# Softmax totals of the wide attention kept in the scores' PSUM bank instead of SBUF

## The chip, the cores and the metric

The kernel runs on all 8 cores of one Trainium2 chip, each with its own share of the batch and without any exchange between cores. The metric is the time on the device in microseconds (us) of the slowest core. The kernel before takes 234.1 us, the median of 3 runs (233.99 to 234.94).

## The reference, cut to what matters

Two models of two attentions and one MLP each stand behind one another. x is (32, 64, 256), the context has the same shape; each core holds 4 sequences of 64 tokens (256 tokens). Layer norm, attention and MLP are all added to the running x. The part that is touched is the attention of the second model, run twice (its "wide" layers), with 16 heads of 128 channels and one extra key and value per head (`bias_k`, `bias_v`), so that the softmax runs over 65 keys:

```
qh = (q_in @ wq + bq).reshape(b, q_len, H, K)
kh = concatenate([(kv_in @ wk + bk).reshape(b, t, H, K), bias_k], axis=1)
vh = concatenate([(kv_in @ wv + bv).reshape(b, t, H, K), bias_v], axis=1)
logits  = einsum('bhqk,bthk->bhqt', qh, kh) / sqrt(K)      # K = 128, H = 16
weights = softmax(logits, axis=-1)                         # over 65 keys
ctx     = einsum('bhqt,bthk->bqhk', weights, vh)
x = x + ctx @ wo + bo
```

## The kernel before, in words

The program is a list of steps (`STEPS`), and each engine walks that same list and does its own part of every step; semaphores (`Signal`) join the parts. What stands in the list, and in which order, is written out by hand in strings and small tables, so the order on each engine's queue is fixed.

Matrix products are made at nearly full fp32 accuracy from pairs of rounded halves: every weight unit of 128 x 1024 arrives by DMA in `stage`, ScalarE (ACT) rounds it into `ring_hi` (line 511), and GpSimd (POOL) subtracts that from the raw weights into `ring_lo` (line 467). Five of the units have their `ring_lo` made by VectorE (DVE, line 641). Three matmuls per product then follow on TensorE (line 254).

A wide layer treats 8 pairs of heads; pair g (0 to 15 over both layers) is what this text calls group g. The steps of a group are:

- Q and K, V: the projections (TensorE into a `fill` bank, ACT or DVE copies them out).
- S: TensorE writes the scores of 4 sequences into one of two PSUM banks `S` (line 966): 128 partitions, 4 x 65 columns, of the 512 of the bank. DVE takes the negated maximum into a spare column of the SBUF tile `e` (line 748) and adds it to the scores (line 750), the result in `e`; ACT raises it (line 572).
- N: on DVE alone, three instructions in a row: the total of `e` over the keys (line 754, four numbers per partition), its reciprocal (line 756), and the probabilities as `e` times the reciprocal (line 758).
- T: TensorE transposes the probabilities into the bank `PT` (line 976), ACT copies them into `blocks` (line 581).
- PV: TensorE multiplies by the values into `C` (line 987), ACT rounds the result into `ctxT_hi` (line 587), DVE makes `ctxT_lo` (line 765).
- out: TensorE adds the pair's part of the output projection into `acc`.

In the steady part of a wide layer TensorE's order is T(g-1), S(g), a projection Q, PV(g-2), out(g-3), T(g), S(g+1), and so on. DVE's is S(g), N(g), PV(g-2), where DVE must have ended N(g) before TensorE can begin T(g). Bank `S` of group g is that of group g-2, so the scores of g must wait until nobody needs what g-2 left there: this is what `scores_free` says (in line 822 the signal `shifted`, given by line 750). POOL works on `ring_lo` whenever ACT has given it a `ring_hi`.

Of the kernel before, what the change touches and what calls it, by code (L numbers as in the profile page):

```python
# [23 lines left out]
ALU = mybir.AluOpType  # L24
# [234 lines left out]
def build(nc, dram, out):  # L259
    with ExitStack() as ctx:  # L260
# [50 lines left out]
        q = [sb(f"q_{n}", [P, 2, T]) for n in range(Q_SLOTS)]  # L311
        e = [sb(f"e_{n}", [P, B, KEYS]) for n in range(2)]
        probs = [sb(f"probs_{n}", [P, B * SEQ]) for n in range(2)]
        total = [sb(f"total_{n}", [P, B]) for n in range(2)]

        fill_bank = [bank(f"fill_{n}") for n in range(FILL_BANKS)]
        S = [bank(f"S_{n}") for n in range(2)]
# [77 lines left out]
        def by_key(st):  # L395

            return s_bank(st)[:, 0:B * KEYS].rearrange("p (b n) -> p b n", n=KEYS)

        def by_seq(ap):
            return ap.rearrange("p (b n) -> p b n", n=SEQ)  # L400
# [201 lines left out]
        def _(dve):  # L602
# [20 lines left out]
            def step(st):  # L623
# [71 lines left out]
                elif kind == "S0":  # L695
                    w, j = key
                    dve.wait_ge(S_full.sem, S_full.after(st))
                    t = j % NT

                    mask = masks[:, 0:SEQ].unsqueeze(1).to_broadcast([P, 2, SEQ]) if w == SELF else by_seq(masks[:, SEQ + t * P:SEQ + (t + 1) * P])  # L700
                    s = s_bank(st)[:, :]
                    dve.tensor_tensor(s.rearrange("p (i b n) -> p b i n", b=2, n=SEQ), s.rearrange("p (i b n) -> p b i n", b=2, n=SEQ),
                                      mask.unsqueeze(2).to_broadcast([P, 2, HEAD_GROUPS, SEQ]), ALU.mult).then_inc(scaled.sem, 1)
                    dve.wait_ge(scaled.sem, scaled.after(st))
                    dve.tensor_tensor(quad(s, w), quad(s, w), masks_of(masked, w, t), ALU.add).then_inc(mask_added.sem, 1)
                elif kind == "E0":
                    w, j = key
                    of = ("S0", w, j)
                    dve.wait_ge(mask_added.sem, mask_added.after(of))
                    s = by_seq(s_bank(of)[:, :])  # L710
                    dve.tensor_reduce(peak0[:, j, :], s, AX.X, ALU.max, negate=True).then_inc(peaked.sem, 1)
                    if (w, j) in SHIFTED_BY_DVE:
                        dve.wait_ge(peaked.sem, peaked.after(of))
                        dve.tensor_tensor(by_seq(scores[j][:, :]), s, peak0[:, j, :].unsqueeze(2)
                                          .to_broadcast([P, 2 * HEAD_GROUPS, SEQ]), ALU.add).then_inc(shifted0.sem, 1)
                elif kind == "O0":
                    w, j = key
                    o = C[:, 0:2 * B * VW].rearrange("p (g n) -> p g n", n=VW)
                    dve.wait_ge(O_full.sem, O_full.after(st))
                    dve.reciprocal(o[:, :, VW - 1], o[:, :, VW - 1]).then_inc(total0_done.sem, 1)  # L720
                    dve.wait_ge(total0_done.sem, total0_done.after(st))

                    dve.tensor_tensor(part0[:, :, :], o[:, :, VW - 1:VW].to_broadcast([P, 2 * B, 2]),
                                      const("half").unsqueeze(1).to_broadcast([P, 2 * B, 2]), ALU.mult).then_inc(part0_done.sem, 1)
                    dve.wait_ge(part0_done.sem, part0_done.after(st))
                    part, t = divmod(j, NT)
                    dve.tensor_tensor(heads[:, part, 2 * t:2 * t + 2, :].rearrange("p b (i e n) -> p (b i) e n", e=2, n=HD0),
                                      o[:, :, 0:2 * HD0].rearrange("p g (e n) -> p g e n", e=2),
                                      part0[:, :, :].unsqueeze(3).to_broadcast([P, 2 * B, 2, HD0]), ALU.mult).then_inc(heads_done.sem, 1)
                elif kind == "ctx0":  # L730
                    dve.wait_ge(ctx_hi.sem, ctx_hi.after(st))
                    dve.tensor_tensor(ctxT[0][1][:, key[1], :], filled(st)[:, 0:T], ctxT[0][0][:, key[1], :].bitcast(F32), ALU.subtract)\
                        .then_inc(ctx_lo.sem, 1)
                elif kind == "V":
                    g = key[0]
                    chunk = g // BV_CHUNK
                    bias = bv_rel[chunk % 2][:, g % BV_CHUNK * 2 * HD1:(g % BV_CHUNK + 1) * 2 * HD1]
                    if g % BV_CHUNK == 0:
                        dve.wait_ge(bv_rel_loaded[chunk % 2], (chunk // 2 + 1) * DMA)
                    dve.wait_ge(full.sem, full.after(st))  # L740
                    dve.tensor_tensor(v[g % KV_SLOTS][:, :, :], filled(st)[:, :].rearrange("p (t n) -> p t n", t=NT),
                                      bias.unsqueeze(1).to_broadcast([P, NT, 2 * HD1]), ALU.add).then_inc(dve_took.sem, 1)
                elif kind == "S":

                    i = key[0] % 2
                    s = by_key(st)
                    dve.wait_ge(S_full.sem, S_full.after(st))
                    dve.tensor_reduce(e[i][:, :, SEQ], s, AX.X, ALU.max, negate=True).then_inc(peak_done.sem, 1)
                    dve.wait_ge(peak_done.sem, peak_done.after(st))
                    dve.tensor_tensor(e[i][:, :, 0:SEQ], s[:, :, 0:SEQ], e[i][:, :, SEQ:KEYS].to_broadcast([P, B, SEQ]), ALU.add).then_inc(shifted.sem, 1)  # L750
                elif kind == "N":
                    i = key[0] % 2
                    dve.wait_ge(raised.sem, raised.after(("S", key[0])))
                    dve.tensor_reduce(total[i][:, :], e[i][:, :, :], AX.X, ALU.add).then_inc(summed.sem, 1)
                    dve.wait_ge(summed.sem, summed.after(st))
                    dve.reciprocal(total[i][:, :], total[i][:, :]).then_inc(total_done.sem, 1)
                    dve.wait_ge(total_done.sem, total_done.after(st))
                    dve.tensor_tensor(by_seq(probs[i][:, :]), e[i][:, :, 0:SEQ], total[i][:, :].unsqueeze(2).to_broadcast([P, B, SEQ]),  # L758
                                      ALU.mult).then_inc(probs_done.sem, 1)
                elif kind == "PV":  # L760
                    g = key[0]

                    dve.wait_ge(ctx_hi.sem, ctx_hi.after(st + (1,)))
                    for odd in range(2):
                        dve.scalar_tensor_tensor(ctxT[g % CTX_SLOTS][1][:, odd, :], C[:, odd * T:(odd + 1) * T], col("xv1", 2 * g + odd),  # L765
                                                 ctxT[g % CTX_SLOTS][0][:, odd, :].bitcast(F32), ALU.add, ALU.subtract).then_inc(ctx_lo.sem, 1)
                elif kind == "up":
                    m, f = key
                    both = slice(2 * f, 2 * f + 2)
                    dve.wait_ge(gelu_done.sem, gelu_done.after(st))  # L770
                    g32 = filled(st)[:, :].rearrange("p (i n) -> p i n", i=2)
                    dve.tensor_copy(gT[0][:, both, :], g32).then_inc(g_hi.sem, 1)
                    dve.wait_ge(g_hi.sem, g_hi.after(st))
                    dve.tensor_tensor(gT[1][:, both, :], g32, gT[0][:, both, :].bitcast(F32), ALU.subtract).then_inc(g_lo.sem, 1)
                elif kind == "add":
                    dve.wait_ge(bias_done.sem, bias_done.after(("z", key[0])))
                    dve.wait_ge(acc_full.sem, acc_full.after(st))

                    def add(t):
                        dve.tensor_tensor(x[:, t, :], acc[:, t * D:(t + 1) * D], x[:, t, :], ALU.add).then_inc(x_added.sem, 1)  # L780

                    if key[0] + 1 < len(BIASES):
                        moments(key[0] + 1, add)
                    else:
                        for t in range(NT):
                            add(t)
                    if key[0] == 1:
                        for n in range(2):
                            last = dve.memset(S[n][:, 0:B * KEYS].rearrange("p (b n) -> p b n", n=KEYS)[:, :, SEQ], 0.0)
                        last.then_inc(set_up.sem, 1)  # L790
# [6 lines left out]
        def _(pe):  # L797
# [17 lines left out]
            def scores_free(st):  # L815
# [2 lines left out]
                if n < 2:  # L818
                    return
                before = SCORES[n - 2]  # L820
                done = shifted if before[0] == "S" else shifted0 if before in shifted0.place else None
                if done is not None:
                    pe.wait_ge(done.sem, done.after(before))
                else:
                    pe.wait_ge(raised0.sem, raised0.after(("E0",) + before[1:]))

# [289 lines left out]
```

## Time and profile before

| | before |
|---|---|
| median of 3 runs | 234.1 us (233.99 to 234.94) |
| the profiled execution, whole | 233.11 us |
| its span, first to last instruction of the slowest core | 231.2 us |
| spans of the 8 cores | 226.9 to 231.2 us |
| TensorE matmul busy | 203.9 us, 88% |
| VectorE busy | 144.0 us, 62% |
| ScalarE busy | 137.1 us, 59% |
| GpSimd busy | 112.3 us, 49% |

The busy times are those of one core over its span. The profiled execution took 1.91 us more than its span, which lies ahead of the first and behind the last instruction. In the rows further down a start is in us from the beginning of the span, "PEld" is TensorE's loading of weights, which runs beside its matmuls, and in square brackets stands the idle time of the engine just before the row, and who ended it.

### The profile page before, as it was taken

To read this page: it belongs to the slowest core of one execution; us is meant where nothing else is said; L and a number is where in the kernel's file an instruction comes from. 1 tells how busy PE (TensorE), PEld (TensorE's weight loads), DVE (VectorE), ACT (ScalarE), POOL (GpSimd) and SP (SyncE) were. 2 spreads that over 40 slices of the span, in tenths; PEclk is the share of its full clock that TensorE was granted. 3 is DMA by queue.
4 is the path that set the end of the run, shared out by engine and by line. 5 is a ranking of instruction groups with operands and counts; after the bars stand their busy time and mean duration, and the time that the engine had idled before them with its cause. 6 is when DMAs were issued, how large, how long until landed. Compare 5 with 4: busy or idle time off the path is not lost.

```text
span 231.2 us, 4357 instructions; the slowest of 8 cores (226.9 to 231.2 us)
## 1 busy us (share of the span) xinstructions
PE 203.9 (88%) x1709; PEld 192.4 (83%) x1709; DVE 144.0 (62%) x312; ACT 137.1 (59%) x274; POOL 112.3 (49%) x65
## 2 busy tenths in 40 slices
PE   0776967998998989996999999995999999989994
PEld 0775867998978989995899999994999998878893
DVE  3186945556889666898257565538266667645572
ACT  2356277544676738942669787694436978642730
POOL 3257466923440675599005553478920258046600
PEclk9979996799999999998899999999799999999999
DMA  3994996200862272978402335214750241000001
GB/s 103 209 319 110 210 359 215 92 3 0 229 227 91 94 186 86 240 214 222 146 3 63 121 95 181 84 44 147 191 174 10 84 112 72 1 3 0 1 3 45
DMA packets 8437, 27.70 MB, mean 120 GB/s; under 512 B 928, under 2 KB 2144, under 8 KB 8416
## 3 DMA queue, kind: packets, MB, share of 16 engines
q1 hardware_dynamic: 8368, 27.39, 40.4%
q8 instruction: 14, 0.23, 0.5%
q14 instruction: 7, 0.06, 0.1%
q10 hardware_dynamic: 48, 0.02, 0.0%
HBM read 27.13 MB, written 0.28 MB: 119 GB/s over the span
## 4 chain that ended last, share of the span: by engine, by line
PE 56%; DVE 13%; ACT 10%; DMA 9%; POOL 6%; issue 3%; SPq 1%; DVEq 0%; ACTq 0%
PE fill L254 28%; PE acc L254 11%; DMA stage<-in_w_units 8%; PE C L987 5%; ACT ring_hi L511 4%; POOL ring_lo L467 4%; PE S L966 3%; DVE z L648 3%; DVE probs L758 2%; PE C L920 2%; PE fill L928 2%; POOL rstd L477 2%; PE PT L976 2%; DVE x_sb L780 2%; ACT scores L551 1%
## 5 line engine op out<-in xcount | busy, mean ns | idle before, releaser
L467 POOL TENSOR_TENSOR ring_lo<-stage,ring_hi 128x1024 fp32r<-128x1024 f32 x39 | 94.5, 2437 | 91.5 <-ACT ring_hi L511 91.5
L511 ACT ACTIVATE ring_hi<-stage 128x1024 fp32r<-128x1024 f32 x44 | 45.7, 1058 | 11.7 <-DMA stage<-in_w_units 11.6
L254 PE MATMUL fill<-hT_hi,ring_hi 128*128 128x256 f32 x108 | 33.9, 317 | 3.1 <-POOL ring_lo L467 2.5
L254 PE MATMUL fill<-hT_hi,ring_lo 128*128 128x256 f32 x108 | 32.0, 299 | 0.0
L254 PE MATMUL fill<-hT_lo,ring_hi 128*128 128x256 f32 x108 | 29.4, 296 | 0.1
L254 PEld LDWEIGHTS fill<-hT_hi,ring_hi 128*128 128x128 f32 x108 | 22.4, 208 | 4.7 <-POOL ring_lo L467 2.7
L567 ACT ACTIVATE kT<-fill,bk_rel 128x256 f32<-128x256 f32 x32 | 13.4, 472 | 20.4 <-PE fill L254 20.4
L765 DVE SCALAR_TENSOR_TENSOR ctxT_lo<-C,small_sb,ctxT_hi 128x256 fp32r<-128x256 f32 x32 | 14.0, 479 | 17.2 <-ACT ctxT_hi L587 17.1
L254 PEld LDWEIGHTS fill<-hT_hi,ring_lo 128*128 128x128 f32 x108 | 22.5, 209 | 0.0
L254 PE MATMUL fill<-c_hi,ring_hi 128*128 128x256 f32 x68 | 20.5, 301 | 1.8 <-issue 1.5
L254 PEld LDWEIGHTS fill<-hT_lo,ring_hi 128*128 128x128 f32 x108 | 21.0, 206 | 0.5 <-DVE hT_lo L664 0.3
L254 PE MATMUL fill<-ring_hi,c_hi 128*128 128x256 f32 x68 | 21.0, 308 | 0.0
L254 PE MATMUL acc<-ring_hi,ctxT_hi 128*128 128x256 f32 x72 | 20.0, 300 | 0.0
L254 PE MATMUL fill<-ring_hi,c_lo 128*128 128x256 f32 x68 | 19.8, 291 | 0.0
L254 PE MATMUL fill<-ring_lo,c_hi 128*128 128x256 f32 x68 | 19.8, 290 | 0.0
L254 PE MATMUL fill<-c_hi,ring_lo 128*128 128x256 f32 x68 | 19.7, 290 | 0.0
L254 PE MATMUL fill<-c_lo,ring_hi 128*128 128x256 f32 x68 | 19.7, 290 | 0.0
L254 PE MATMUL acc<-ring_lo,ctxT_hi 128*128 128x256 f32 x72 | 18.8, 282 | 0.0
L987 PE MATMUL C<-blocks,v 128*128 128x128 f32 x128 | 17.2, 277 | 1.2 <-ACT blocks L581 1.1
L567 ACT ACTIVATE q<-fill,small_sb 128x256 f32<-128x256 f32 x32 | 13.4, 471 | 6.9 <-PE fill L254 6.7
L987 PEld LDWEIGHTS C<-blocks,v 128*128 128x128 f32 x128 | 15.6, 191 | 1.8 <-ACT blocks L581 1.8
L581 ACT ACTIVATE blocks<-PT 64x256 f32<-64x256 f32 x32 | 12.1, 377 | 6.9 <-PE PT L976 6.6
(97 smaller groups left out, 497.4 us busy)
## 6 DMA issues: line engine op xcount, KB each, us to landing
stage<-in_w_units SPq DMA_DIRECT2D x44, 512.0 KB, 5.3
bv_rel<-bv_scratch SPq DMA_DIRECT2D x4, 512.0 KB, 7.0
rows_sb<-in_rows SPq DMA_DIRECT2D x1, 896.0 KB, 11.3
x_sb<-in_x SPq DMA_DIRECT2D x1, 256.0 KB, 3.0
heads<-in_cT SPq DMA_DIRECT2D x1, 256.0 KB, 11.5
out<-x_sb SPq DMA_DIRECT2D x2, 128.0 KB, 1.8
small_sb<-in_small SPq DMA_DIRECT2D x1, 188.0 KB, 3.9
masks<-in_masks SPq DMA_DIRECT2D x1, 160.0 KB, 11.1
```

What stands on the lines that cost most here:

```text
L254: done = pe.matmul(out, weights(a, part), moving(b, part), start=(first and n == 0), stop=(last and n == len(products) - 1))
L467: pool.tensor_tensor(lo[:, :], raw(key[0])[:, :], hi[:, :].bitcast(F32), ALU.subtract).then_inc(unit_lo[False].sem, 1)
L477: pool.tensor_tensor(rstd[:, t:t + 1], rstd[:, t:t + 1], power[:, t:t + 1], ALU.pow).then_inc(rstd_done.sem, 1)
L511: act.activation(unit(u)[0][:, :], raw(u)[:, :], ACT.Copy).then_inc(unit_hi.sem, 1)
L567: last = act.activation(dst[:, odd, :], filled(st)[:, odd * T:(odd + 1) * T], ACT.Identity, bias=bias)
L581: last = act.activation(blocks[g % 2][part, :, :, part].rearrange("p e t q -> p t e q"), pt[part, :, :, :], ACT.Copy)
L648: dve.tensor_scalar(z[:, t, :], x[:, t, :], mv[:, t, 0:1], rstd[:, t:t + 1], ALU.subtract, ALU.mult)\
L758: dve.tensor_tensor(by_seq(probs[i][:, :]), e[i][:, :, 0:SEQ], total[i][:, :].unsqueeze(2).to_broadcast([P, B, SEQ]), ALU.mult).then_inc(p ...
L765: dve.scalar_tensor_tensor(ctxT[g % CTX_SLOTS][1][:, odd, :], C[:, odd * T:(odd + 1) * T], col("xv1", 2 * g + odd), ctxT[g % CTX_SLOTS][0] ...
L780: dve.tensor_tensor(x[:, t, :], acc[:, t * D:(t + 1) * D], x[:, t, :], ALU.add).then_inc(x_added.sem, 1)
L966: last = pe.matmul(by_key(st)[odd * SEQ:(odd + 1) * SEQ, b, 0:SEQ], q[g % Q_SLOTS][:, odd, tok], kT[g % KV_SLOTS][:, odd, tok], start=True ...
L987: last = pe.matmul(C[:, first:first + P], v[g % KV_SLOTS][:, t, odd * HD1:(odd + 1) * HD1], blocks[g % 2][:, odd, t, :], start=True, stop= ...
```

## The change

The SBUF tile `total` goes. The totals of group g are now written into the last four columns (508 to 511) of the bank `S` that holds the scores of that group (which fill columns 0 to 259), inverted there, and read from there by the multiplication. So the reduction now reads SBUF and writes PSUM, the reciprocal reads and writes PSUM, and the multiplication reads `e` from SBUF and the reciprocals from PSUM, where it read both from SBUF before. The last use of a bank is now the multiplication of group g-2, and TensorE's wait before the scores of g is for `probs_done` instead of `shifted`.

No instruction is added, removed or moved on any engine. On DVE, group 10's part reads before:

```order
L754 TENSOR_REDUCE total<-e 128x4 [waits raised]
L756 RECIPROCAL total<-total 128x4 [waits summed]
L758 TENSOR_TENSOR probs<-e,total 128x256 [waits total_done]
```

and now:

```order
L758 TENSOR_REDUCE S<-e 128x4 [waits raised]
L760 RECIPROCAL S<-S 128x4 [waits summed]
L762 TENSOR_TENSOR probs<-e,S 128x256 [waits total_done]
```

The three stand in the same place between the same neighbours in all 16 groups, and only their operands differ. On TensorE, at the scores of a group in the steady part of a wide layer, the queue reads before:

```order
L976 MATMUL PT<-small_sb,probs 128x128 [waits T_taken,probs_done]
L976 MATMUL PT<-small_sb,probs 128x128
L966 MATMUL S<-kT,q 64x64 [waits shifted,act_took]
L966 MATMUL S<-kT,q 64x64 x7
```

and now:

```order
L981 MATMUL PT<-small_sb,probs 128x128 [waits T_taken,probs_done]
L981 MATMUL PT<-small_sb,probs 128x128
L971 MATMUL S<-kT,q 64x64 [waits probs_done,act_took]
L971 MATMUL S<-kT,q 64x64 x7
```

Only the name of the awaited signal changed, at 14 places. The transposes of group g-2, which stand ahead of the scores of g in the same queue, have waited for that same count of `probs_done` already.

```diff
@@ build
-        total = [sb(f"total_{n}", [P, B]) for n in range(2)]
...
+        def total_of(g):
+
+            return s_bank(("S", g))[:, BANK - B:BANK]
...
                 elif kind == "N":
                     i = key[0] % 2
+                    total = total_of(key[0])
                     dve.wait_ge(raised.sem, raised.after(("S", key[0])))
-                    dve.tensor_reduce(total[i][:, :], e[i][:, :, :], AX.X, ALU.add).then_inc(summed.sem, 1)
+                    dve.tensor_reduce(total, e[i][:, :, :], AX.X, ALU.add).then_inc(summed.sem, 1)
                     dve.wait_ge(summed.sem, summed.after(st))
-                    dve.reciprocal(total[i][:, :], total[i][:, :]).then_inc(total_done.sem, 1)
+                    dve.reciprocal(total, total).then_inc(total_done.sem, 1)
                     dve.wait_ge(total_done.sem, total_done.after(st))
-                    dve.tensor_tensor(by_seq(probs[i][:, :]), e[i][:, :, 0:SEQ], total[i][:, :].unsqueeze(2).to_broadcast([P, B, SEQ]),
+                    dve.tensor_tensor(by_seq(probs[i][:, :]), e[i][:, :, 0:SEQ], total.unsqueeze(2).to_broadcast([P, B, SEQ]),
                                       ALU.mult).then_inc(probs_done.sem, 1)
...
                 before = SCORES[n - 2]
-                done = shifted if before[0] == "S" else shifted0 if before in shifted0.place else None
-                if done is not None:
-                    pe.wait_ge(done.sem, done.after(before))
+                if before[0] == "S":
+                    pe.wait_ge(probs_done.sem, probs_done.after(("N", before[1])))
+                elif before in shifted0.place:
+                    pe.wait_ge(shifted0.sem, shifted0.after(before))
                 else:
                     pe.wait_ge(raised0.sem, raised0.after(("E0",) + before[1:]))
```

## Rows read from the trace of the kernel before

**Rows 1.** Groups of DVE instructions: busy us, mean ns of one, then idle before.

```profile
L758 DVE TENSOR_TENSOR probs<-e,total 128x256 f32<-128x256 f32 x16 | 10.4, 651 | 0.6
L748 DVE TENSOR_REDUCE e<-S 128x4 f32<-128x260 f32 x16 | 6.9, 429 | 14.0 <-PE S L966 13.9
L750 DVE TENSOR_TENSOR e<-S,e 128x256 f32<-128x256 f32 x16 | 6.8, 425 | 0.6
L754 DVE TENSOR_REDUCE total<-e 128x4 f32<-128x260 f32 x16 | 6.8, 424 | 7.2 <-ACT e L572 7.1
L659 DVE TENSOR_SCALAR fill<-fill,small_sb 128x256 f32<-128x256 f32 x12 | 6.6, 552 | 6.9 <-PE fill L868 4.4 <-ACT hT_hi L522 2.4
L756 DVE RECIPROCAL total<-total 128x4 f32<-128x4 f32 x16 | 2.9, 178 | 0.6
L720 DVE RECIPROCAL C<-C 128x8 f32<-128x8 f32 x8 | 1.7, 211 | 1.9 <-PE C L920 1.7
```

**Rows 2.** DVE in order of time: start us, us of one, instruction, idle before.

```profile
124.34 0.82 DVE L758 TENSOR_TENSOR probs<-e,total 128x256 f32<-128x256 f32 x1
...
157.91 0.41 DVE L648 TENSOR_SCALAR z<-x_sb,mv,rstd 128x256 f32<-128x256 f32 x1
...
170.62 0.43 DVE L758 TENSOR_TENSOR probs<-e,total 128x256 f32<-128x256 f32 x1
...
184.56 1.73 DVE L758 TENSOR_TENSOR probs<-e,total 128x256 f32<-128x256 f32 x1
...
192.70 0.43 DVE L750 TENSOR_TENSOR e<-S,e 128x256 f32<-128x256 f32 x1
193.83 0.42 DVE L754 TENSOR_REDUCE total<-e 128x4 f32<-128x260 f32 x1 [0.70 <-ACT e L572]
194.28 0.18 DVE L756 RECIPROCAL total<-total 128x4 f32<-128x4 f32 x1
194.50 2.35 DVE L758 TENSOR_TENSOR probs<-e,total 128x256 f32<-128x256 f32 x1
...
204.84 0.42 DVE L758 TENSOR_TENSOR probs<-e,total 128x256 f32<-128x256 f32 x1
```

**Rows 3.** POOL in order of time, same columns.

```profile
122.50 2.37 POOL L467 TENSOR_TENSOR ring_lo<-stage,ring_hi 128x1024 fp32r<-128x1024 f32 x1 [12.37 <-ACT ring_hi L511]
...
183.62 2.38 POOL L467 TENSOR_TENSOR ring_lo<-stage,ring_hi 128x1024 fp32r<-128x1024 f32 x1 [14.28 <-ACT ring_hi L511]
...
191.83 4.74 POOL L467 TENSOR_TENSOR ring_lo<-stage,ring_hi 128x1024 fp32r<-128x1024 f32 x2 [2.73 <-ACT ring_hi L511]
```

**Rows 4.** Weight loads of TensorE around six of the transposes, same columns.

```profile
125.20 0.31 PEld L254 LDWEIGHTS acc<-ring_hi,ctxT_lo 128*128 128x128 f32 x2
...
125.45 0.24 PEld L976 LDWEIGHTS PT<-small_sb,probs 128*128 128x128 f32 x2
...
171.33 0.24 PEld L976 LDWEIGHTS PT<-small_sb,probs 128*128 128x128 f32 x2
...
175.00 0.20 PEld L976 LDWEIGHTS PT<-small_sb,probs 128*128 128x128 f32 x2 [0.25 <-DVE probs L758]
...
185.70 0.31 PEld L254 LDWEIGHTS acc<-ring_hi,ctxT_lo 128*128 128x128 f32 x2
...
186.34 0.20 PEld L976 LDWEIGHTS PT<-small_sb,probs 128*128 128x128 f32 x2 [0.33 <-DVE probs L758]
...
195.62 0.31 PEld L254 LDWEIGHTS acc<-ring_hi,ctxT_lo 128*128 128x128 f32 x2
196.90 0.20 PEld L976 LDWEIGHTS PT<-small_sb,probs 128*128 128x128 f32 x2 [0.96 <-DVE probs L758]
...
205.33 0.24 PEld L976 LDWEIGHTS PT<-small_sb,probs 128*128 128x128 f32 x2
```

**Rows 5.** ACT behind the transposes of group 11, in order of time, same columns.

```profile
186.82 0.77 ACT L581 ACTIVATE blocks<-PT 64x256 f32<-64x256 f32 x2 [0.20 <-PE PT L976]
...
189.07 0.84 ACT L567 ACTIVATE q<-fill,small_sb 128x256 f32<-128x256 f32 x2 [0.28 <-PE fill L254]
```

## The prediction

> **What bounds the kernel now.** I read the page first: TensorE has matmuls under way for 203.9 of 231.2 us, so a change on VectorE (DVE) can only give what TensorE waits for DVE, and can only cost where DVE's delay reaches TensorE. Next came the groups of DVE instructions, because all that changes are three of them. The multiplication at line 758 stands out: it means 651 ns, while the same-sized tensor_tensor at line 750 means 425 ns [rows 1]. The order of time says why: of the 16 multiplications 13 take 0.42 to 0.43 us, as those of groups 8 and 15 do, and three take 0.82, 1.73 and 2.35 us (groups 2, 11 and 13) [rows 2]. The sum fits: 13 x 0.425 + 4.90 = 10.4 us, what the group shows [rows 1].
>
> The three long ones all begin while GpSimd (POOL) is inside a subtraction at line 467, and all end 0.28 to 0.29 us behind that instruction's end: 124.34 + 0.82 = 125.16 against 122.50 + 2.37 = 124.87; 184.56 + 1.73 = 186.29 against 183.62 + 2.38 = 186.00; 194.50 + 2.35 = 196.85 against 191.83 + 4.74 = 196.57, where the multiplication waits for the second of two subtractions in a row [rows 2, 3]. The DVE instructions right ahead are not held: with POOL busy from 191.83 to 196.57, line 750 at 192.70 takes 0.43 us, line 754 takes 0.42 and line 756 takes 0.18 [rows 2, 3]. Line 750 reads one operand in PSUM and one in SBUF, the other two read SBUF only once. So what is held is the form with two SBUF operands, and nothing else in this chain.
>
> The Trainium skill, page "SBUF — State Buffer", section "Who interferes with whom", says that a DVE instruction with two SBUF inputs and a GpSimd instruction that reads SBUF exclude one another for the whole instruction. By that rule the new multiplication is free of POOL, and the trace agrees at 192.70 (0.43 us).
>
> **What the stalls cost.** TensorE needs the product for the transposes of the same group. Undisturbed, the weight load of the transposes begins 0.25 us after the last double load of `out` begins (125.20, 125.45): this is group 2, whose 0.82 us cost TensorE nothing. In group 11 it begins at 186.34 after 185.70, that is 0.64, so 0.39 us lost; in group 13 at 196.90 after 195.62, that is 1.28, so 1.03 us lost [rows 4]. The idle times in brackets, 0.33 and 0.96, are the same waits seen without the usual overlap. Sum: 1.42 us to gain, out of 3.6 us by which the three instructions are too long.
>
> Does the end follow? Behind group 11 ACT copies the transposed block 0.20 us after it was free, so the copy itself could come only 0.20 earlier, not 0.39. But further on ACT waits again for TensorE, 0.28 us ahead of Q's copy at 189.07 [rows 5], so ACT is not what sets that stretch, and I let the whole 0.39 through. Behind group 13, POOL's first subtraction is done by 191.83 + 2.37 = 194.2, and TensorE reaches the next projection only after the transposes, which cannot begin before 195.87 [rows 3, 4]; nothing else was late.
>
> **What the change adds.** Per group, on DVE: a reduction that writes PSUM, a reciprocal in PSUM, a multiplication whose second operand is in PSUM.
> - Reduction. PSUM to SBUF it takes 429 ns against 424 SBUF to SBUF: +5. No row writes PSUM from a reduction; the nearest that stays in PSUM is line 659 (552 ns) against the undisturbed line 648 (410 ns) for equal size, +140 as the upper end, 0 as the lower [rows 1, 2].
> - Reciprocal. Line 720 in PSUM takes 211 ns for 8 elements, line 756 takes 178 for 4 in SBUF [rows 1]. Between 0 (all of it is the count) and +33 ns; the same +140 is the far end.
> - Multiplication. 425 (line 750, PSUM and SBUF) against 0.42 to 0.43 undisturbed: 0. But no row has PSUM as the second operand; far end again +140, nothing excludes a few ns less.
>
> I take X = 5 + 33 + 0 = 0.04 us per group, from the nearest rows; the bounds are 0 and 0.42. In all 16 groups this is 0.6 us of DVE's time, and TensorE's work hides it where DVE is early. The slack between the multiplication's end and the transposes' load is 0 in group 9 (TensorE waited 0.25 us), 205.33 - 205.26 = 0.07 in group 15, 171.33 - 171.05 = 0.28 in group 8, and 125.45 - 124.77 = 0.68 in group 2 once its stall is gone [rows 2, 4]. So 0.04 us are paid once, in group 9; 0.42 us would cost 0.42 + 0.35 + 0.14 = 0.91.
>
> The Trainium skill, page "VectorE: DVE Perf Modes", section "The TRN2 errata — SBUF-src ops pay a fixed extra latency per instruction", speaks against the change: its table gives a DVE instruction from PSUM 120 cycles of fixed cost and one from SBUF 58, which at its 0.96 GHz is an estimate of 65 ns more for each of the reciprocal and the multiplication. The sum would then lose 0.13 + 0.06 us and stand at 232.9. The trace sides with the smaller number (429 against 424 ns for the two reductions of 260 elements).
>
> The changed wait ahead of the scores costs nothing: the transposes of group g-2 stand earlier in TensorE's queue and wait for the same count. No DMA, no other queue is touched.
>
> **The sum.** -1.42 + 0.04 = -1.38 us. The profiled execution is 233.11 us (231.2 of span and 1.91 around it) and becomes 231.7; it lies 1.0 us below the median of the runs shown, so I carry the difference to the median: 234.1 - 1.4 = 232.7 us.
>
> **The rivals.**
> - The gain is passed on only in part. If ACT is what sets the pace behind group 11, 0.20 of the 0.39 us get through: 1.42 - 0.19 - 0.04 = 1.19, 232.9 us. For it: ACT's wait before that copy is just 0.20. Against it: its later wait of 0.28. With PSUM costs at their upper bound instead, the gain is 1.42 - 0.91 = 0.51: 233.6 us. Together these stand for a gain of half a per cent or less.
> - The change doesn't do what it says: the multiplication is held by POOL all the same, since writing `probs` or reading `e` needs what POOL holds. Then 234.1 + 0.04, about 234.1. Against it: lines 750 and 754 read and write SBUF beside POOL at full speed.
> - Slower: PSUM as a broadcast second operand, seen in no row, runs at a fraction of the rate, and N becomes later than TensorE. Losses are X in group 9, X - 0.07 in 15, X - 0.28 in 8, X - 0.68 in 2. Three of them eat the 1.42 us at X = 0.59; from there it is slower. At X = 0.9 they make 2.6 us, so 234.1 - 1.4 + 2.6 = 235.3 us. For it only that the form is new; against it that PSUM as first operand costs nothing [rows 1].
>
> **How the numbers follow.** Forecast 0.64; partial gain 0.22 (of it 0.12 for the PSUM costs); stalls stay 0.08; slower 0.06. About half a per cent (1.17 us) is what a measurement of this kernel can tell from no change. The forecast of 1.38 us clears it by only 0.2, and the runs shown span 0.95 us, so 0.54 of its 0.64 count as faster; of the partial gains, at 1.19 and 0.51, 0.05; together 0.59. Slower is 0.05 of the last case's 0.06. The rest, 0.36, is within. The range: 232.0 below (the forecast and 0.7 of scatter), 234.2 above, which takes in partial gains, the bounds of the PSUM costs and stalls that stay; outside are the slower case and 0.08 of scatter.
>
> **What would show it.** In the profile after, the multiplication's 16 instances all at 0.42 to 0.45 us, also those that begin inside a line 467 subtraction, and the group mean near 430 instead of 651. TensorE's waits for it in groups 11 and 13 are gone, that in group 9 stays at 0.25 to 0.30. The reduction near 430, the reciprocal between 178 and 211. The span shrinks by 1.2 to 1.5 us on every core. The forecast is wrong if a multiplication exceeds 0.6 us, if TensorE waits for it in groups 8 or 15, or if those two waits reappear behind another line.

## The result, and the profile after

| | before | after |
|---|---|---|
| median of 18 runs, first comparison | 233.98 us (232.35 to 235.9) | 231.99 us (231.08 to 233.5) |
| ratio of after to before | 1 | 0.9925, 95% interval 0.9899 to 0.9951 |
| ratio in a second comparison, on another chip | 1 | 0.9947, 0.9904 to 0.999 |
| span of the slowest core, profiled execution | 231.2 us | 230.0 us |
| from the transposes of group 8 to those of group 15 | 34.00 to 34.02 us | 32.70 to 32.73 us |

The ratios, though not the medians, leave out executions more than 1.5% longer than the fastest of the same kernel: in c2 and c4 further down these are three of 250 to 253 us, which ran at a lower granted clock, and also five of 232.5 to 233.9 us, since the fastest of these two kernels are unusually short (229.4 and 229.0 us).

The first comparison says 1.75 us faster (0.75%, 1.15 to 2.4 us). The stretch in the last line is measured between the starts of two weight loads of TensorE, and on every core it is 1.28 to 1.31 us shorter. Most conclusions below rest on this stretch and not on the whole time, because the runs of one kernel differ by 2.4 to 3.6 us while this stretch repeats to some 0.03 us on all cores of a kernel.

The rest of the wide layers did not change: from the transposes of group 0 to those of group 7 it takes 31.59 to 31.61 us on every core of both kernels. Group 2's stall lay in there, so its end gave nothing. What scatters lies ahead: the third of the six stages, the last one ahead of the wide layers, ends 96.6 to 100.9 us from the start on the cores of before and 96.9 to 101.0 on those of after.

The page of the profile after, its first lines and the lines of the chain of waits:

```profile
span 230.0 us, 4357 instructions; the slowest of 8 cores (224.4 to 230.0 us)
## 1 busy us (share of the span) xinstructions
PE 203.4 (88%) x1709; PEld 192.3 (84%) x1709; DVE 141.1 (61%) x312; ACT 137.1 (60%) x274; POOL 112.3 (49%) x65
...
PE 61%; DVE 11%; DMA 9%; ACT 8%; POOL 6%; issue 3%; SPq 1%; DVEq 0%; ACTq 0%
```

VectorE (DVE) is busy 2.9 us less and every other engine within 0.5 us of before; DVE's share of the chain went from 13% to 11%. The multiplication, 2% of the chain before, no longer appears among its lines.

Groups of DVE instructions after (busy us, mean ns of one, idle before), against [rows 1]:

```profile
L758 DVE TENSOR_REDUCE S<-e 128x4 f32<-128x260 f32 x16 | 6.9, 432 | 7.2 <-ACT e L575 7.1
L762 DVE TENSOR_TENSOR probs<-e,S 128x256 f32<-128x256 f32 x16 | 6.7, 420 | 0.5
L760 DVE RECIPROCAL S<-S 128x4 f32<-128x4 f32 x16 | 3.1, 192 | 0.6
```

The mean multiplication takes 420 instead of 651 ns, and all 16 lie between 420 and 422. The reduction into PSUM costs 8 ns more (432 against 424), the reciprocal in PSUM 14 more (192 against 178).

DVE and GpSimd (POOL) in order of time after, at the two places that cost time before, against [rows 2, 3] (start us, us, instruction):

```profile
184.76 0.42 DVE L762 TENSOR_TENSOR probs<-e,S 128x256 f32<-128x256 f32 x1
...
194.35 0.42 DVE L762 TENSOR_TENSOR probs<-e,S 128x256 f32<-128x256 f32 x1
```

```profile
183.80 2.39 POOL L470 TENSOR_TENSOR ring_lo<-stage,ring_hi 128x1024 fp32r<-128x1024 f32 x1 [14.29 <-ACT ring_hi L514]
...
191.66 4.75 POOL L470 TENSOR_TENSOR ring_lo<-stage,ring_hi 128x1024 fp32r<-128x1024 f32 x2 [2.40 <-ACT ring_hi L514]
```

Both multiplications still begin while POOL is inside a subtraction, as before, and now they are not held: the overlap is the same, the operand is another.

TensorE's weight loads of the transposes of groups 8, 9, 11, 13 and 15 after, against [rows 4], and between them the first load of projection Q behind group 11, which is used further down:

```profile
171.47 0.24 PEld L981 LDWEIGHTS PT<-small_sb,probs 128*128 128x128 f32 x2
...
175.16 0.20 PEld L981 LDWEIGHTS PT<-small_sb,probs 128*128 128x128 f32 x2 [0.27 <-DVE probs L762]
...
186.14 0.24 PEld L981 LDWEIGHTS PT<-small_sb,probs 128*128 128x128 f32 x2
...
187.16 0.19 PEld L254 LDWEIGHTS fill<-hT_hi,ring_hi 128*128 128x128 f32 x1
...
195.72 0.24 PEld L981 LDWEIGHTS PT<-small_sb,probs 128*128 128x128 f32 x2
...
204.19 0.23 PEld L981 LDWEIGHTS PT<-small_sb,probs 128*128 128x128 f32 x2
```

The waits of 0.33 and 0.96 us are gone, the one of 0.25 in group 9 is 0.27. From group 8 to 15: 204.19 - 171.47 = 32.72, against 34.00.

### The profile page after: what moved, and what is told of

It is laid out like the page before. It is cut to its first block, busy times and chain, and to the rows that moved or that the text cites. A ratio compares the mean times of both kernels' runs of the same rounds, so it can differ in the third digit from the quotient of the medians.

```text
span 230.0 us, 4357 instructions; the slowest of 8 cores (224.4 to 230.0 us)
## 1 busy us (share of the span) xinstructions
PE 203.4 (88%) x1709; PEld 192.3 (84%) x1709; DVE 141.1 (61%) x312; ACT 137.1 (60%) x274; POOL 112.3 (49%) x65
## 4 chain that ended last, share of the span: by engine, by line
PE 61%; DVE 11%; DMA 9%; ACT 8%; POOL 6%; issue 3%; SPq 1%; DVEq 0%; ACTq 0%
PE fill L254 30%; PE acc L254 13%; DMA stage<-in_w_units 9%; PE C L992 6%; POOL ring_lo L470 4%; PE S L971 4%; DVE z L651 3%; ACT ring_hi L514 2%; PE C L925 2%; PE fill L933 2%; PE PT L913 2%; POOL rstd L480 2%; DVE x_sb L784 2%; ACT scores L554 1%; PE PT L981 1%
## 5 line engine op out<-in xcount | busy, mean ns | idle before, releaser
L254 PE MATMUL fill<-hT_hi,ring_lo 128*128 128x256 f32 x108 | 31.5, 295 | 0.0
L751 DVE TENSOR_REDUCE e<-S 128x4 f32<-128x260 f32 x16 | 6.9, 429 | 14.3 <-PE S L971 14.2
```

What stands on the lines that cost most here:

```text
L254: done = pe.matmul(out, weights(a, part), moving(b, part), start=(first and n == 0), stop=(last and n == len(products) - 1))
```

## The experiments

The theory: the whole gain is the end of the two stalls in groups 11 and 13, which came from the second SBUF operand. Rivals: the later wait ahead of the scores plays a part; totals in PSUM help or hurt by themselves; the stall of group 2 counts too; DVE's chain is paid everywhere. In every table line "stretch" is the one from group 8 to group 15, over all 8 cores of the profiled execution, as a difference of rows that are rounded to 0.01 us.

| kernel | median us | ratio to before (95%) | stretch us |
|---|---|---|---|
| c1, wait only | 233.14 | 1.0015 (0.9985 to 1.0046) | 33.98 to 34.02 |
| c2, PSUM in groups 11 and 13 | 232.01 | 0.9943 (0.9907 to 0.998) | 32.68 to 32.70 |
| c3, PSUM in the other 14 | 233.09 | 0.9995 (0.9966 to 1.0025) | 34.01 to 34.04 |
| c4, the changed kernel again | 232.09 | 0.9947 (0.9904 to 0.999) | 32.69 to 32.73 |
| d1, reciprocal back to SBUF | 235.37 | 1.0015 (0.9971 to 1.0059) | 34.02 to 34.03 (from e2) |
| d2, POOL waits twice | 235.81 | 1.0054 (1.0017 to 1.0091) | 33.63 to 33.66 |
| e4, POOL waits four times | 233.25 | 1.0025 (0.999 to 1.0059) | 34.26 to 34.29 |
| d4, two more reciprocals | 235.53 | 1.0004 (0.9961 to 1.0048) | 33.57 to 33.59 |
| d3, changed, z first at one norm | 229.03 | 0.9743 (0.9691 to 0.9794) | 32.70 to 32.72 |
| e1, changed, z first at both | 224.92 | 0.9632 (0.9581 to 0.9684) | 32.70 to 32.73 |
| e3, before, z first at both | 227.53 | 0.9765 (0.9716 to 0.9814) | 33.95 to 33.97 |

The c, d and e kernels ran on three chips, on which the kernel before took 232.65, 235.36 and 232.06 us; each ratio is to the kernel before on the same chip.

**c1: only the wait.** Edit against before:

```diff
-                done = shifted if before[0] == "S" else shifted0 if before in shifted0.place else None
...
+                if before[0] == "S":
+                    pe.wait_ge(probs_done.sem, probs_done.after(("N", before[1])))
```

> The kernel before with one edit: TensorE's wait ahead of the scores of group g is for the end of the multiplication of group g-2 instead of the end of its shift. Totals stay in SBUF. My theory (the gain is the freed multiplication, the new wait never binds): time as before, within 0.1 us in the trace; the multiplications of groups 2, 11 and 13 still take 0.82, 1.73 and 2.35 us, and TensorE waits for them 0.33 and 0.96 us. Rival (the later wait costs something, or spaces the scores so that collisions go): the span moves by 0.3 us or more either way, or TensorE shows a wait at the scores for the multiplication.

Measured: 1.0015, stretch as before, the long multiplications 0.82 to 0.83, 1.73 to 1.74 and 2.35 us on all cores, TensorE's waits 0.33 and 0.96. The later wait does nothing that the stretch shows, for good or bad.

**c2 and c3: PSUM totals in some groups only.** Edit against the changed kernel (c2; in c3 the condition is `g not in (11, 13)`):

```diff
         def total_of(g):
-            return s_bank(("S", g))[:, BANK - B:BANK]
+            if g in (11, 13):
+                return s_bank(("S", g))[:, BANK - B:BANK]
+            return total_sb[g % 2][:, :]
```

> Totals in PSUM in groups 11 and 13 only, SBUF in the other 14 groups (the changed wait everywhere). Theory: the whole gain of the change, 1.3 to 1.4 us against before (ratio about 0.994), since only these two stalls reach TensorE; from the transposes of group 8 to those of group 15 the trace shows 34.00 - 1.3 = 32.7 us, as after the change. Group 2 stays at 0.82 us and costs nothing. Rival (the gain comes from PSUM totals in every group, or from the stall of group 2 as well): a visibly smaller gain, under 0.9 us.

> Totals in PSUM in 14 groups, SBUF in groups 11 and 13. Theory: as before, at most 0.05 us longer from the transposes of group 8 to those of group 15 (34.0 us), the multiplications of 11 and 13 still at 1.73 and 2.35 us, that of group 2 at 0.42. Rival (something else in PSUM totals gives a part of the gain): 0.4 us or more faster than before.

Measured: with two groups in PSUM the stretch is 32.69, 0.03 shorter than with all of them, and the ratio is that of the changed kernel beside it. With the other 14 it is 34.03, the time is that of before. The stall of group 2 is left in c2 (0.82 to 0.83 us) and gone in c3, and neither shows in the time. In c3's order of time both forms stand in one program. The first row below is group 2, now with its total in PSUM and not held although POOL is at work; the four others are groups 10 to 13, of which only 11 and 13 begin beside POOL:

```profile
123.54 0.42 DVE L765 TENSOR_TENSOR probs<-e,S 128x256 f32<-128x256 f32 x1
...
179.18 0.42 DVE L765 TENSOR_TENSOR probs<-e,S 128x256 f32<-128x256 f32 x1
183.76 1.73 DVE L765 TENSOR_TENSOR probs<-e,total 128x256 f32<-128x256 f32 x1
188.71 0.42 DVE L765 TENSOR_TENSOR probs<-e,S 128x256 f32<-128x256 f32 x1
193.69 2.35 DVE L765 TENSOR_TENSOR probs<-e,total 128x256 f32<-128x256 f32 x1
```

```profile
121.69 2.38 POOL L473 TENSOR_TENSOR ring_lo<-stage,ring_hi 128x1024 fp32r<-128x1024 f32 x1 [12.37 <-ACT ring_hi L517]
```

So the gain is made in two of 16 groups, and the price of PSUM totals in 14 groups is 0.03 us of the stretch.

**c4: the changed kernel again.** No edit.

> The changed kernel itself, beside the other three on one chip. From its trace: 1.28 us shorter from group 8 to group 15, so a ratio of 0.9945 to before. The rival is that the change gives more than this path shows, for example in the start of the kernel or in granted clock: then a ratio near 0.9925 or below, and equally below that of the kernel with two groups only.

Measured 0.9947 on this chip, with the stretch at 32.72 again. The intervals of both comparisons of the changed kernel contain 0.9945, so nothing beyond the stretch has to be explained. They are wide, though: 0.6 us to either side in the first comparison and 1.0 in the second.

**d1 and e2: the operand alone.** Edit against the changed kernel:

```diff
-                    dve.reciprocal(total, total).then_inc(total_done.sem, 1)
+                    dve.reciprocal(total_sb[i][:, :], total).then_inc(total_done.sem, 1)
...
-  total.unsqueeze(2).to_broadcast([P, B, SEQ])
+  total_sb[i][:, :].unsqueeze(2).to_broadcast([P, B, SEQ])
```

> As after the change, but the reciprocal reads its totals in PSUM and writes them to an SBUF tile, from which the multiplication reads: two SBUF operands again, with totals in PSUM. Theory (it is the second SBUF operand of the multiplication that POOL holds up): the three stalls of 0.82, 1.73 and 2.35 us are back and the time is that of before, plus 0.0 to 0.05 us. Rival (the totals' place, or the timing around the multiplication, matters): the stalls stay away or have other lengths.

d1's time is as before, ratio 1.0015. The execution that was profiled took 477 us, twice all others (233.7 to 237.3 us), for a reason that is not known, so e2 is the same kernel profiled once more.

> The kernel with totals in PSUM, reciprocals in SBUF and so two SBUF operands in the multiplication, once more, since its first profile came from an execution twice as long as all others. Theory: multiplications of groups 2, 11 and 13 at 0.8, 1.7 and 2.35 us, TensorE waiting for them 0.33 and 0.96 us, 34.0 us from group 8 to group 15. Rival (the totals' place matters): multiplications all at 0.42.

Measured: the stalls are back at 0.81 to 0.82, 1.72 and 2.34 us, TensorE waits 0.33 and 0.96, the stretch is 34.03. Totals in PSUM, reduction in PSUM, wait late: all as in the changed kernel but for where the reciprocals lie, and with them the multiplication's second operand. The reciprocal itself takes no part in the stall, since only the multiplication is long. This settles the operand.

**d2 and e4: keep POOL away instead.** Edit against before (e4 has `{("qo", 13): 11, ("qo", 14): 12, ("qo", 15): 13, ("w1", 1, 0): 14}`):

```diff
                     pool.wait_ge(unit_hi.sem, unit_hi.after(key[0]))
+                    held = {("qo", 13): 11, ("w1", 1, 0): 13}.get(key[0])
+                    if held is not None:
+                        pool.wait_ge(probs_done.sem, probs_done.after(("N", held)))
```

> The kernel before (all totals in SBUF) with two waits added on POOL: the subtraction for group 13's Q and O weights begins only after the multiplication of group 11, and that for the MLP's first weights only after the multiplication of group 13. Theory (whoever begins first keeps the other out, nothing else in the multiplication is slow): multiplications 11 and 13 take 0.42 us with two SBUF operands, POOL begins 1 us later at the first place and about 0.7 us later at the second, nobody waits for POOL, and the gain is that of the change plus the 0.04 us of PSUM costs: 1.3 to 1.4 us against before. Rival (POOL's delay reaches TensorE through the weights of group 13): a part of the gain is lost and TensorE shows a wait for the low halves.

Measured: multiplications 11 and 13 at 0.42 us with both operands in SBUF, as the theory has it. But the stretch is 33.65, a gain of 0.35 and not 1.3. Between the transposes of groups 11 and 12 stand 5.75 us instead of 4.79. In that trace the multiplication of group 12 takes 1.30 us, POOL's queue having moved into it, and I took it for the cause. The next run shows that I was wrong.

> The kernel before with POOL kept out of the way four times: the subtractions for the weights of groups 13, 14 and 15 and for the MLP's first begin only after the multiplications of groups 11, 12, 13 and 14. With only the first and the last held in this way, the stalls of 11 and 13 went, but POOL's queue then met the multiplication of group 12, which took 1.30 us and cost 0.96. Theory: all multiplications from group 11 on take 0.42 us with both operands in SBUF, and groups 8 to 15 take 32.7 us, as with totals in PSUM. Rival (POOL is now so late that TensorE waits for low halves in front of Q of groups 14 or 15, or group 15 collides): more than 33.0 us.

Measured: all multiplications from group 11 on at 0.42 to 0.43, and yet 5.75 us between groups 11 and 12, and 5.43 between 13 and 14; stretch 34.28. What TensorE's projection waited for stands in e4's list of waits from 165 to 215 us:

```profile
PE fill L254 <- POOL ring_lo L470: 1.5, 2, 0.9
```

That is 1.5 us in 2 waits, of which the longest 0.9. In order of time, on one core, POOL and then TensorE's weight loads:

```profile
185.06 2.37 POOL L470 TENSOR_TENSOR ring_lo<-stage,ring_hi 128x1024 fp32r<-128x1024 f32 x1 [16.12 <-DVE probs L761]
```

```profile
185.56 0.24 PEld L979 LDWEIGHTS PT<-small_sb,probs 128*128 128x128 f32 x2
...
187.55 0.19 PEld L254 LDWEIGHTS fill<-hT_hi,ring_hi 128*128 128x128 f32 x1 [1.03 <-issue]
...
197.77 0.19 PEld L254 LDWEIGHTS fill<-hT_hi,ring_hi 128*128 128x128 f32 x1 [0.71 <-issue]
```

POOL's subtraction for group 13, begun at 185.06 behind the multiplication, ends at 187.43, and the projection Q of group 13 starts at 187.55 after 1.03 us of idle time. The same row stands in d2's list of waits, at 0.9 us once. The sum fits: 32.69 + 0.96 + 0.64 = 34.29. The rival named ahead of d2, POOL's delay reaching TensorE through the weights of group 13, was true; the 1.30 us multiplication beside it cost nothing.

How much room POOL had is read from the changed kernel, counted from the transposes of group 11: there the subtraction begins 2.34 us ahead of them (183.80 against 186.14) and ends at 186.19, and the projection begins at 187.16. With the 0.12 us that e4 shows between the two (187.43 to 187.55), that is 0.85 us of room. In e4 the subtraction begins only 0.50 us ahead of the transposes, so 1.84 later, and 1.84 - 0.85 = 0.99 is about the 0.96 that was lost. These two ways of taking turns don't work at this place; removing the conflict gives the 1.3 us.

d2's whole time is above before (1.0054) though its stretch is shorter. In its profiled execution the loss lies elsewhere: on three of its cores the way from the end of the third stage to the transposes of group 0 takes 19.3 to 20.1 us instead of 17.0. The edit can't reach that place, as both waits stand behind it in POOL's queue, and d4, on the same chip with another edit, shows the same on three cores. The kernel before has no trace on that chip, so why d2's time lies above it stays open.

**d4: how much slack DVE has.** Edit against the changed kernel: the reciprocal three times in a row, each waiting for the last, 0.46 us more per group.

> The changed kernel with the reciprocal taken three times in every group (each returns the other's input), 0.46 us more of DVE's chain in each of the 16 groups. Theory of slack: TensorE loses 0.46 us in group 9, 0.41 in group 15 (slack 0.05), 0.19 in group 8 (slack 0.27) and nothing elsewhere: 1.06 us against after, about the time of before. Rival (DVE's chain is paid in every group): 7.4 us against after. Rival (TensorE has slack everywhere): none.

Measured in the stretch: 33.57 - 32.72 = 0.85, and 0.25 more ahead of it, where group 8's transposes come late (from those of group 7 it takes 22.17 instead of 21.92 on most cores). By group it is 0.25, 0.40 and 0.45 us in groups 8, 9 and 15, where 0.19, 0.46 and 0.41 were expected. Sum 1.10 against 1.06 expected, and 16 x 0.46 = 7.4 is refuted. The weight loads of groups 8, 9 and 15 in its trace:

```profile
174.54 0.20 PEld L982 LDWEIGHTS PT<-small_sb,probs 128*128 128x128 f32 x2 [0.18 <-DVE probs L763]
178.63 0.20 PEld L982 LDWEIGHTS PT<-small_sb,probs 128*128 128x128 f32 x2 [0.71 <-DVE probs L763]
...
208.11 0.20 PEld L982 LDWEIGHTS PT<-small_sb,probs 128*128 128x128 f32 x2 [0.40 <-DVE probs L763]
```

**d3, e1 and e3: the same conflict at another instruction.** In the trace after, TensorE's longest waits in the wide stages are not for a softmax but for z, the normalised x, ahead of each wide layer (order of time, one fence each for POOL, DVE and TensorE):

```profile
158.21 0.67 POOL L480 TENSOR_TENSOR rstd<-rstd,power 128x1 f32<-128x1 f32 x1 [0.19 <-DVE rstd L621]
158.85 9.40 POOL L470 TENSOR_TENSOR ring_lo<-stage,ring_hi 128x1024 fp32r<-128x1024 f32 x4
```

```profile
158.06 0.41 DVE L651 TENSOR_SCALAR z<-x_sb,mv,rstd 128x256 f32<-128x256 f32 x1
158.92 2.42 DVE L651 TENSOR_SCALAR z<-x_sb,mv,rstd 128x256 f32<-128x256 f32 x1 [0.45 <-POOL rstd L480]
```

```profile
161.40 0.44 PE L873 MATMUL fill<-small_sb,z 128*128 128x128 f32 x2 [2.37 <-DVE z L651]
```

The first half of z takes 0.41 us. The second needs POOL's last power, and POOL begins its next subtraction 0.07 us ahead of it; it takes 2.42. The Trainium skill, page "SBUF — State Buffer", section "Who interferes with whom", names tensor_scalar too, among the operations that can take the port pair that DVE shares with GpSimd, when they run in a mode that uses both ports; and it says that issue order decides who blocks. The trace agrees that the instruction is held (2.42 us beside POOL, 0.41 without) and that the one begun first kept the other out. It doesn't show such a mode: 0.41 us is no faster than the 0.42 of a tensor_tensor of that size.

d3 adds to the changed kernel a wait for z on POOL at step z of both norms; e1 and e3 (on before) put it directly behind the two powers, which is what counts at the second norm:

```diff
                     for t in range(NT):
                         pool.wait_ge(eps_done.sem, eps_done.after(st + (t,)))
                         pool.tensor_tensor(rstd[:, t:t + 1], rstd[:, t:t + 1], power[:, t:t + 1], ALU.pow).then_inc(rstd_done.sem, 1)
+                    if key[0] in (3, 4):
+                        pool.wait_ge(z_done.sem, z_done.after(("z", key[0], NT - 1)))
```

> The changed kernel with one more edit: at the layer norms ahead of the two wide layers POOL waits until DVE has made z before it goes on to the next weight subtraction. In the trace of after, the second half of z takes 2.42 us there, beside a subtraction begun 0.03 us earlier, and TensorE waits for it 2.03 and 2.37 us, after which the granted clock is at its lower level for some us in the second place. Theory (same exclusion, other instruction): z takes 0.41 us, TensorE's two waits shrink by 2.0 us each, at most 0.5 us is given back since POOL's four subtractions end 0.45 us later, and some of the low clock goes: 3.5 to 6 us against after. Rival (POOL's later weights are what TensorE then waits for): at most 1 us against after, with TensorE waiting for the low halves.

> The changed kernel with POOL waiting for z at both norms ahead of the wide layers, now directly behind its two powers, so that no weight subtraction lies between (in the kernel with the first form of this edit three subtractions still stood ahead of the wait at the second norm, and its second half of z still took 2.42 us). Theory: z takes 0.41 us in all halves of both norms on every core; from the end of the third stage to the first transposes about 14.4 us (17.0 before), from the end of the fourth stage to the transposes of group 8 about 13.5 us (15.57 before) or less if the clock stays up, and 32.72 us for groups 8 to 15: 6 us or more below before, ratio 0.968 to 0.975. Rival (the later weights of POOL then decide behind the second norm): TensorE waits there for the low halves and the second place gives less than 0.7 us.

> The kernel before (totals in SBUF) with the same two waits for z on POOL. Theory: the two effects add, so it is above the changed kernel with these waits by the 1.3 us of groups 11 and 13, and 34.0 us long from group 8 to group 15, unless POOL's shifted subtractions meet other multiplications. Rival (the waits for z already shift POOL so that the multiplications are free): 32.7 us there, and no difference between the two.

Measured, in us: from the end of the third stage to the transposes of group 0, and from the end of the fourth to those of group 8 (the start of DVE's first addition to x is the end of a stage):

| kernel | to group 0 | to group 8 |
|---|---|---|
| before, 6 and 2 cores | 16.95 to 16.99, and 15.54 to 15.55 | 15.49 to 15.58 on all |
| after, 8 cores | 16.8 to 17.0, one at 15.55 | 15.50 to 15.57, one at 14.15 |
| d2 and d4, 3 cores each | 19.3 to 20.1 | 15.55 to 15.81 |
| d3 | 13.98 to 14.74 | 14.13 to 16.56 |
| e1 | 13.51 to 13.54 | 12.12 to 12.15 |
| e3 | 13.52 to 13.55 | 13.26 to 13.28 |

d3 gained at the first norm only, which I had not foreseen: at the second norm POOL still went from its powers straight into a subtraction, and the second half of z still took 2.42 us. e1 gains 3.44 us at each norm, more than the stall of 2.0: the rest is the clock. In these stretches, before on core 6 and e1 on core 3 (columns: busy us of PE, PEld, DVE, ACT, POOL, then granted clock as a share of the full one, DMA share, GB/s):

```profile
104.00:114.00 10.00, 7.80 (x60) 7.02 (x58) 4.94 (x7) 3.52 (x9) 6.13 (x4) 0.83 0.78 213
158.00:168.00 10.00, 7.47 (x49) 6.75 (x49) 5.14 (x7) 3.66 (x8) 9.94 (x5) 0.83 0.58 163
```

```profile
101.00:111.00 10.00, 9.51 (x89) 8.71 (x89) 6.20 (x17) 6.36 (x13) 9.20 (x6) 1.00 0.70 222
155.00:165.00 10.00, 9.48 (x87) 8.62 (x88) 5.51 (x13) 4.38 (x11) 9.47 (x5) 1.00 0.51 177
```

Before, the clock was granted at 0.83 on average behind the idle TensorE; it runs a part of the time at 1.2 instead of 2.4 GHz. In e1 it stays at 1.00, and 3.44 - 2.0 = 1.4 us per norm come from that. This is the same 1.4 us by which two cores of before are faster at the first norm (15.54 against 16.97), and one of these, core 3, has 1.00 from 104 to 114 us with the stall still there. On the chip of the e kernels the link is clear. Over the 10 us that begin 3 us behind the end of the stage, e2 and e4, which have the stall, show 0.83 in 29 of 32 cases (8 cores, two norms, two kernels), and e1 and e3, which don't, 1.00 in all 32. So the stall makes the drop likely, not certain, and whether a core meets it is part of the scatter of the runs. Nor is the stall the only way into the lower clock: in d3, on another chip, core 1 has both halves of z at 0.40 and 0.41 us at the first norm and yet 0.81 from 102 to 112 us. The one core of d3 that needs 16.56 us at the second norm has 0.66 from 152 to 162 us. What set the clock there stays open. The cores with 19.3 to 20.1 are another case of the same race at the first norm: in d2's trace on core 5 the first half of z, 0.14 us later than POOL's subtraction, is held as well, and both halves together take 4.71 us (104.00 to 108.71) where they take 2.95 on core 6 of before. Why more cores lost that race on one chip was not tried.

The sum for e1: 3.44 + 3.44 + 1.28 = 8.2 us, a ratio of 0.965, measured 0.9632 (0.9581 to 0.9684). It is faster than both kernels.

e3 shows that the two edits do more than add. With z first but totals in SBUF, POOL's four subtractions come 0.5 us later, and the multiplication of group 8 runs into the last of them (e3 in order of time: DVE, then POOL, then TensorE's weight load):

```profile
164.97 1.79 DVE L760 TENSOR_TENSOR probs<-e,total 128x256 f32<-128x256 f32 x1
```

```profile
157.05 9.42 POOL L467 TENSOR_TENSOR ring_lo<-stage,ring_hi 128x1024 fp32r<-128x1024 f32 x4 [0.53 <-DVE z L650]
```

```profile
166.81 0.20 PEld L978 LDWEIGHTS PT<-small_sb,probs 128*128 128x128 f32 x2 [1.07 <-DVE probs L760]
```

This costs 1.14 us (13.27 against 12.13 to group 8), beside the 1.26 of groups 11 and 13. With z first the change is therefore worth 2.4 us of path, nearly twice as much as without. In e1 POOL's four subtractions lie as in e3, and the multiplication of group 8 begins inside them too, but it reads its reciprocals from PSUM and isn't held (core 3, DVE, then POOL):

```profile
163.77 0.42 DVE L764 TENSOR_TENSOR probs<-e,S 128x256 f32<-128x256 f32 x1
```

```profile
155.82 9.44 POOL L470 TENSOR_TENSOR ring_lo<-stage,ring_hi 128x1024 fp32r<-128x1024 f32 x4 [0.53 <-DVE z L653]
```

## Why the prediction held, step by step

The time: 232.7 us forecast, 231.99 measured beside a before of 233.98. The result lies at the lower edge of the range of 232.0 to 234.2. In relative terms 0.6% forecast, 0.75% measured in the first comparison and 0.53% in the second, and the path gives 1.28 of 234 us, 0.55%. What the first comparison shows beyond the path, 0.2%, is inside its interval and nothing in the traces accounts for it. The mechanism is judged by the stretch, 1.28 us measured for 1.38 forecast.

- *What is held is the form with two SBUF operands.* Shown: c3 has both forms beside POOL in one program (group 2 free, 11 and 13 held), e2 brings the stalls back with that operand alone, and d2 has 0.42 us with two SBUF operands once POOL is away. "And nothing else in this chain" holds for the chain of the softmax; z, ahead of it, is held as well.
- *Two of three stalls count.* Shown by c2 and c3, and by the 31.6 us from group 0 to group 7 that didn't change with group 2's stall. Forecast 0.39 and 1.03; measured from transposes to transposes 5.17 to 4.79 and 5.80 to 4.79, 0.38 and 1.01. But the step behind each stall got longer, 4.75 to 4.79: two weight loads that had to wait take 0.20 us together [rows 4], and now take 0.24, so a late start was in part made good at once. This 0.08 I had not counted, and it is most of the difference between 1.38 and 1.28.
- *ACT lets the whole 0.39 through.* It did; the rival with 0.20 is refuted by the 4.79 of that step.
- *PSUM costs X = 0.04 us per group, bounds 0 and 0.42.* Measured +8 ns for the reduction, +14 for the reciprocal, -6 for the multiplication: 0.016, where I had taken 5, 33 and 0. The reciprocal was over-sized: line 720's 33 ns more were mostly its 8 elements. The 65 ns more per PSUM source, an estimate from the Trainium skill's page "VectorE: DVE Perf Modes", section "The TRN2 errata — SBUF-src ops pay a fixed extra latency per instruction", is not what these instructions show (+14 and -6 ns); the measurement decides.
- *Paid once, in group 9, and the slacks of groups 15 and 8.* Group 9's wait went from 0.25 to 0.27. d4 confirms the slacks with a known dose to within 0.06 us each: 1.10 us for 1.06.
- *The changed wait costs nothing.* Shown by c1.
- *The span shrinks by 1.2 to 1.5 us on every core.* This step failed. The spans of the same core differ by 1.2 to 4.5 us between the two profiles. The starts ahead of the wide layers are not the same from one execution to the next (the transposes of group 0 begin at 113.6 to 117.9 us on the 8 cores of before), and the lower clock behind z's stall comes on some cores and not on others, at 1.4 us. One should compare stretches between two marks on the path, not spans.

## What to carry to other kernels

When DVE and POOL both read SBUF, look for DVE instructions of one kind whose longest is a multiple of their median, and compare their ends with POOL's: a common end 0.28 us behind POOL's was the mark of the conflict here. Moving a small operand into spare PSUM columns removed it in every group, wherever POOL's work lay, for 16 ns of DVE's time per group; making POOL wait pays only where POOL has room, which must be read from who waits for POOL's result. And what a stall is worth is read from the waits of the bounding engine: 3.6 us of stalls were worth 1.3 here, while two stalls of 2.0 us that emptied TensorE were worth 3.4 each, as the lower clock behind them went too.

## What the runs showed of the hardware that I had not expected

- PSUM as the second, broadcast operand of a multiplication costs nothing: 420 to 423 ns in the changed kernel against 424 to 427 with SBUF.
- A held multiplication ends 0.28 to 0.29 us behind POOL's recorded end although it needs 0.42 alone. If all of its 0.42 us come after the hold, it is let in some 0.14 us ahead of that recorded end; this is an estimate, as the recorded ends on POOL are rough. A multiplication that begins 0.01 us behind the end (group 3 in before, at 128.65 against 126.25 + 2.39 = 128.64) is not held at all.
- A tensor_scalar from SBUF to SBUF with two per-partition scalars is held by POOL as well, at 0.41 us alone and 2.42 beside it. A gap of 2.0 to 2.4 us on TensorE was followed on most cores by a granted clock of 0.83 on average over 10 us (part of the time at 1.2 instead of 2.4 GHz), at a further cost of 1.4 us.
